# Packing eight tiles after the projections, keeping transposed x in a ring, and sharing the weighing of values between VectorE and ScalarE

### Which function is being tuned?

```python
adj = jnp.maximum(adjacency_matrix, jnp.eye(n, dtype=adjacency_matrix.dtype))
keys = jnp.einsum('nj,hjk->hnk', node_matrix, Wks)
queries = jnp.einsum('nj,hjk->hnk', node_matrix, Wqs)
values = jnp.einsum('nj,hjk->hnk', node_matrix, Wvs)
atts = jnp.einsum('hqk,hmk->hqm', queries, keys) / key_dim ** 0.5
atts = atts - 1e+16 * (1.0 - adj)[None, :, :]
atts = jax.nn.softmax(atts, axis=-1)
return jnp.einsum('hqm,hmk,hko->qo', atts, values, Wo)
...
x = _layernorm(x + _L0_gnn_ref(x, adj, L0_gnn_Wks, L0_gnn_Wqs, L0_gnn_Wvs, L0_gnn_Wo), axis=-1)
```

### Which lines change?

Sixteen tiles instead of twenty are packed among the projections, more closely spaced, and eight instead of four behind them. The sort of the first half is taken up directly after tile 15, the list of its neighbours is made after the scan of tile 19. The transposed x of a tile goes to one of eight places in the memory of the key and value weights, and the residual is added by transposing it back, so that the gathered x is free after its transpose. Of a tile's slots a quarter (a third for three slots) is weighed by ScalarE, one head at a time: 24 of 114 slots, 192 operations.

```diff
-    EARLY = 20
-    BETWEEN = 4
+    EARLY = GT
+    BETWEEN = 8
...
+    SHARE = [c // 4 if c > 3 else c // 3 for c in CAP]
...
+    PLACES_AT = 20
+    LISTS_AFTER = 19
...
+        def kept(t):
+
+            u = t % (2 * SIDES)
+            first = u % SIDES * D
+            return w[:, u // SIDES, first:first + D].rearrange("p (c q) -> p c q", c=DC)
...
-            return [t for t in range(EARLY) if n == (2 + 5 * t // 4 if t < GT else 22 + 2 * (t - GT))]
+            return [t for t in range(EARLY) if n == 1 + 9 * t // 8]
...
                 if t >= RING:
-                    pool.wait_ge(y_ps, t - RING + 1)
+                    pool.wait_ge(xqT_ps, t - RING + 1)
...
-            for t in range(SIDES):
+            for t in range(2):
                 fetch_x(t)
...
-                if t == GT + 2:
+                if t == GT:
                     pe.wait_ge(rank_ok, 1)
...
-                if GT in scans(n):
+                if n == PLACES_AT:
                     pe.wait_ge(sort_consts, 4)
-                    pe.wait_ge(keys_ok, GT + 1)
+                    pe.wait_ge(keys_ok, GT)
                     places(0)
...
-                    if a % WEIGHED == 0:
+                    if a >= CAP[t] - SHARE[t]:
+                        pe.wait_ge(weighted_act, sum(SHARE[:t]) + a - (CAP[t] - SHARE[t]) + 1)
+                    elif a % WEIGHED == 0:
                         done += 1
                         pe.wait_ge(weighted, done)
...
-                nc.tensor.matmul(banks[Y_PS][:, 0:D], ident[:], xq(t), start=True, stop=False)
+                for c in range(DC):
+                    nc.tensor.matmul(banks[Y_PS][:, c * P:(c + 1) * P], kept(t)[:, c, :], ident[:],
+                                     start=(c == 0), stop=False, is_transpose=True)
...
+            def weigh(t):
+
+                v = gathered(t)
+                act.wait_ge(probs, t + 1)
+                for a in range(CAP[t] - SHARE[t], CAP[t]):
+                    for h in range(H):
+                        part = v[:, a, HK + h * KD:HK + (h + 1) * KD]
+                        last = nc.scalar.activation(part, part, ACT.Copy, scale=pr[:, t % SIDES, a, h:h + 1])
+                    last.then_inc(weighted_act, 1)
...
                 if v < T:
                     weights(v)
+                if 1 <= v <= T:
+                    weigh(v - 1)
                 if v >= 2:
                     join(v - 2)
...
             for t in range(EARLY):
                 scan(t)
-                if t == GT - 1:
-                    count_degrees(0)
-                if t == GT:
-                    find_places(0)
-            lists(0)
+            count_degrees(0)
+            find_places(0)
+            itself(GT)
             for t in range(EARLY, FIRST_LATE):
                 scan(t)
+                if t == LISTS_AFTER:
+                    lists(0)
...
-                for a in range(0, c, WEIGHED):
-                    b = min(a + WEIGHED, c)
+                for a in range(0, c - SHARE[t], WEIGHED):
+                    b = min(a + WEIGHED, c - SHARE[t])
```

More of the change, by code:

```diff
@@ L249, in graph_attention_resnorm_kernel @@
         weighted = sem("weighted")
+        weighted_act = sem("weighted_act")
         oT_copied = sem("oT_copied")
@@ L338, in weighings @@
         def weighings(t):
-            return sum(-(-CAP[i] // WEIGHED) for i in range(t))
+            return sum(-(-(CAP[i] - SHARE[i]) // WEIGHED) for i in range(t))
         def adj_buffer(t):
@@ L582, in query @@
                 for c in range(DC):
-                    last = nc.tensor.matmul(banks[Q_PS + t % 2][:], xT[:, 0, c, :], w[:, c, 2 * HK:],
+                    last = nc.tensor.matmul(banks[Q_PS + t % 2][:], kept(t)[:, c, :], w[:, c, 2 * HK:],
                                             start=(c == 0), stop=(c == DC - 1))
@@ L749, in turned @@
                     act.wait_ge(kv_ps, 2 * T)
-                nc.scalar.copy(xT[:, 0, :, :], banks[XQ_PS][:, 0:D].rearrange("p (c q) -> p c q", c=DC)).then_inc(xqT_ok, 1)
+                if t >= 2 * SIDES:
+                    act.wait_ge(y_ps, t - 2 * SIDES + 1)
+                nc.scalar.copy(kept(t), banks[XQ_PS][:, 0:D].rearrange("p (c q) -> p c q", c=DC)).then_inc(xqT_ok, 1)
             def weights(t):
@@ L963, in scan @@
             def scan(t):
-                if t + 1 < T:
+                if t + 1 < T and t != GT - 1:
                     itself(t + 1)
```

### What does the profiler show before the change?

How to read it: one execution, slowest core, us unless ns; L and a number is a source line. 1 busy time by engine, 2 the same in 40 slices (tenths; PEclk the granted TensorE clock), 3 DMA queues, 4 the chain that set the end, 5 groups by cost and what they waited for, 6 DMA issues and landing times. The chain is left out here.

```text
span 516.2 us, 5411 instructions
## 1 busy us (share of the span) xinstructions
PE 407.2 (79%) x1569; PEld 234.5 (45%) x1582; DVE 316.9 (61%) x801; ACT 164.8 (32%) x481; POOL 236.5 (46%) x226
## 2 busy tenths in 40 slices
PE   5987999978979998687699319497795984399970
PEld 2433444433434443364456117365573752277660
DVE  1103425151450355877997999788996964999930
ACT  2322222221323320032235203434463550223680
POOL 2000000000037125775067778788787777787320
PEclk9998999997989999799799759978998896579995
DMA  9999999999999999999996503887678795757010
GB/s 289 378 413 409 410 412 409 379 321 402 397 412 377 396 394 410 404 407 406 406 338 231 159 7 116 262 272 249 216 243 271 222 311 171 237 185 252 30 40 14
DMA packets 55119, 150.46 MB, mean 291 GB/s; under 512 B 14942, under 2 KB 20062, under 8 KB 55088
## 3 DMA queue, kind: packets, MB, share of 16 engines
q1 hardware_dynamic: 25376, 69.35, 35.0%
q0 software_dynamic: 20640, 59.90, 34.4%
q10 hardware_dynamic: 9072, 20.84, 10.4%
HBM read 137.64 MB, written 21.25 MB: 308 GB/s over the span
## 5 line engine op out<-in xcount | busy, mean ns | idle before, releaser
L469 POOL DMA_INDIRECT arena<-kv_table,near x114 | 126.9, 1113 | 58.6 <-issue 33.8
L545 PE MATMUL bank<-w,xT 128*128 128x512 f32 x256 | 119.3, 611 | 1.6 <-DMA w<-in_L_gnn_Wks_dram 1.6
L598 PE MATMUL bank<-ident,arena 128*128 128x128 f32 x456 | 65.1, 301 | 55.1 <-DVE arena L1042 54.8
L433 POOL DMA_INDIRECT order_table<-rec,rank x32 | 32.5, 1015 | 153.6 <-DVE rank L948 144.4
L598 PEld LDWEIGHTS bank<-ident,arena 128*128 128x128 f32 x456 | 58.5, 157 | 62.9 <-issue 58.7
L996 DVE TENSOR_TENSOR row<-arena,bank 128x1024 f32<-128x1024 f32 (+5 forms) x34 | 65.8, 1935 | 21.6 <-DMA arena<-kv_table,near 16.6
L861 DVE TENSOR_TENSOR arena<-arena,ident 128x128 f32<-128x128 f32 x32 | 9.2, 287 | 110.6 <-DMA arena<-in_adj_dram 110.6
L521 PE MATMUL bank<-arena,digit 128*128 128x512 bf16 x243 | 65.3, 411 | 12.1 <-DVE arena L861 11.2
L583 PE MATMUL bank<-w,xT 128*128 128x512 f32 x128 | 67.9, 656 | 6.3 <-DVE lg L1027 5.3
L545 PEld LDWEIGHTS bank<-w,xT 128*128 128x128 f32 x256 | 48.1, 198 | 50.9 <-issue 50.9
L1042 DVE TENSOR_TENSOR arena<-arena,pr 128x1536 f32<-128x1536 f32 (+2 forms) x48 | 67.0, 1422 | 1.1
(11 more groups left out here) (87 smaller groups left out, 337.7 us busy)
## 6 DMA issues: line engine op xcount, KB each, us to landing
arena<-in_adj_dram SPq DMA_DIRECT2D x128, 512.0 KB, 18.1
kv_table<-row ACTq DMA_DIRECT2D x32, 512.0 KB, 7.4
row_x<-in_x_dram ACTq DMA_DIRECT2D x31, 128.0 KB, 7.1
arena<-kv_table,near POOLq DMA_INDIRECT x114, 5.5
w<-in_L_gnn_Wks_dram SPq DMA_DIRECT2D x2, 256.0 KB, 4.1
w<-in_L_gnn_Wvs_dram SPq DMA_DIRECT2D x2, 256.0 KB, 4.9
w<-in_L_gnn_Wqs_dram SPq DMA_DIRECT2D x2, 256.0 KB, 17.7
wo_sb<-in_L_gnn_Wo_dram SPq DMA_DIRECT2D x1, 512.0 KB, 8.3
```

Source lines behind the costliest of these rows:

```text
L433: nc.gpsimd.indirect_dma_start(order[:, :], bass.IndirectOffsetOnAxis(ap=rank[:, i:i + 1], axis=0), rec[:, i, :], None).then_inc(order_out ...
L469: nc.gpsimd.indirect_dma_start(gathered(t)[:, a, :], None, kv[:, :], bass.IndirectOffsetOnAxis(ap=near[:, place, 1 + a:2 + a], axis=0), bo ...
L545: last = nc.tensor.matmul(banks[KV + 2 * (n % 2) + j][:], xT[:, n % 2, c, :], w[:, c, j * HK:(j + 1) * HK], start=(c == 0), stop=(c == DC ...
L598: last = nc.tensor.matmul(banks[OT_PS[t % 2]][:, k * P:(k + 1) * P], v[:, a, HK + k * P:HK + (k + 1) * P], ident[:], start=(a == 0 and k = ...
```

### How fast was the old version?

| | |
|---|---|
| time, median of 3 runs (us) | 517.02 (515.79 to 518.35) |
| profiled execution: its own time, its span (us) | 517.99, 516.2 |
| TensorE busy (us, share of span) | 407.2, 79% |
| VectorE busy | 316.9, 61% |
| GpSimd busy | 236.5, 46% |
| ScalarE busy | 164.8, 32% |
| busy in 130 to 195 us (65 us): TensorE, VectorE, GpSimd | 61.73, 24.48, 20.54 |
| busy in 380 to 410 us (30 us): TensorE, VectorE, GpSimd | 24.32, 24.42, 23.59 |
| busy in 440 to 470 us (30 us): TensorE, VectorE, GpSimd | 20.00, 29.48, 23.77 |

### Faster or slower?

The kernel now needs 2.7% more time.

The kernel takes 530.74 us (528.34 to 532.60, 4 runs) against 516.66 us (515.79 to 518.35, 4 runs): 1.0266 times as long, 95% interval 1.0216 to 1.0315. The prediction was 514.0 us.

What follows compares the result with a forecast made beforehand. TensorE bounds the kernel to about 188 us, GpSimd's gathers from 259.64, then VectorE's tail. 0 to 1 us lost at the start, 4.5 gained, 1.5 lost in the tail: about 3 us faster, 514.0 us, range 508 to 520.

Steps and rivals of the forecast that it cites:

- the projections' end: TensorE among the projections: four fewer packs of 2.2 us take about 9 us, so projections are over near 178 us.
- What is given back behind the projections: Projections' end to first gather: four packs (9 us) and decoding (6.8 us) use up the earlier end; 0 to 1 us lost.
- The tail: Last tiles: 4.5 us gained from VectorE's eight slots fewer, 1.5 us lost with ScalarE in the chain; about 3 us net.
- The cost of a slot: Weighing a slot: VectorE saves 0.54 us per slot handed over; ScalarE's eight operations take an estimated 1.5 to 2 us.
- the chain: Last tiles: ScalarE stands itself in the chain, which gives 1 to 2 us of VectorE's gain back.
- The prediction's other side: Late lists slip first gather and GpSimd's issue by 5 us, ScalarE's 192 operations eat tail's gain: 522 us; slower 0.19.
- the ring: Ring of transposed x, eight places in the key and value weights' memory: removes no wait that the prediction sees.

Runs made afterwards that it cites:

- the execution of 538.83 us: Longest execution of the whole change with the diagonal of tile 21 set ahead of the decoding of tiles 16 to 19; that kernel took 530.52 us, ratio 1.0274.
- The ring alone: Kernel before with only the ring of transposed x added, packing of before and no slots on ScalarE: 519.08 us against 516.82, ratio 1.0048.
- the sharing on top of it: Kernel before with the ring of transposed x and ScalarE's 24 slots added, packing of before: 521.00 us, ratio 1.0111.
- the last sitting: Runs on another chip, beside the kernel before at 516.57 us: whole change with spacing of before, 522.15 us; without sharing in the last eight tiles, 522.82 us.

### Why was the prediction wrong?

The prediction was 514.0 us, faster; the kernel took 530.74 us against 516.66. The main cause is the tighter spacing of the packs among the projections, a part of the change that the prediction read past: with the spacing of before put back, and all else of the change kept, the kernel took 522.15 us, so 8.6 of the 14.1 us are the spacing's. (That edit also moves the sort's counts from behind projection 20 to behind projection 23; VectorE still stands idle 29.1 us after them, until the next pack.)

**The step that failed: the projections' end.** The prediction took four packs of 2.2 us from TensorE, as if TensorE alone set the length of this stage, and put the end of the projections near 178 us. It came at 184.87 us. TensorE's work did shrink, but the stage up to tile 15 is paced by the adjacency tiles that the DMA engines bring: in the first 130 us after the change their mean busy share is 1.00, at 379 GB/s; with the spacing of before it is 1.00 at 383 GB/s, over 134 us. The queue that loads the tiles waited for room only 1.7 us in these 130 us, so the buffers are not what holds it. An estimate from the traces: a tile of 2.10 MB with 9/8 projections' x and stores (0.66 MB each) is 2.83 MB, for which TensorE needs 9/8 x 3.66 + 2.23 = 6.35 us; that asks for 446 GB/s. The best slices of that stage show 413. The spacing of before, with 5/4 projections per tile, asks for an estimated 429, so there TensorE has to wait as well, but less: it waited 14.8 us for tiles among the projections after the change, 8.3 before it and 8.4 with the spacing of before put back; and another 2.6 us for x after it. The longest of these waits, 6.3 us (4.7 with the wider spacing), is for tile 13, the first that the queue loads behind the query and output weights, which it issues from 83.70 to 101.75 us.

What those waits cost can be counted. With the tight spacing tile 15 was packed at 130.3 us, with the wide one at 134.8: 4.5 us earlier. That is about what the data allow: the wide one brings three more projections' x and stores by then, 1.97 MB or an estimated 5.2 us at 379 GB/s. But with the tight one only 18 projections were done by then and not 21, and three at 3.66 us are 11.0 us. The difference, 6.5 us, and the 2.6 us of waits for x make 9.1 of the 9.8 us between 175.08 and 184.87. The wide spacing had used the DMA engines' time for projections; the tight one left TensorE standing. These are single traces: in three others with the tight spacing the projections ended at 181.24 to 183.38 us.

**What is given back behind the projections: right at first, then too small.** The prediction said that four more packs and a decoding behind the projections use up their earlier end, with the first gather 20 us behind it, and that the arena wait ends within 2 us of before (259.64 us). The 20 us held: 20.3 us in the whole change (184.87 to 205.19) and 20.3 with the spacing of before (175.08 to 195.41). But from the first gather to the end of the arena wait, which the prediction left as it was (61.6 us before), it was 65.9 us in the whole change and 67.1 with the spacing of before. So with the spacing of before the first gather went out 2.65 us earlier than before the change, and the arena wait ended at 262.55, 2.9 us later; the forecast came near by two misses that cancel. In the whole change it ended at 271.05: of the 11.4 us, 6.9 are the projections' end against 178 and 4.3 this stretch. In it the packs of tiles 21 to 23 and a second decoding stand ahead of the first score; from the projections' end to the first score it is 34.4 us where it was 20.0. Setting the diagonal of tile 21 before the first decoding moved TensorE's pause behind that pack but didn't change the time (530.52 us).

**The tail, wrong in sign.** The prediction expected about 4.5 us from VectorE's eight slots fewer in the last tiles, less 1 to 2 us because ScalarE stands in the chain there. From the last gather to the last scatter the kernel took 34.61 us in place of 30.64, so 4.0 us more. With the sharing on and the packing of before it was 34.83 us; with no sharing it was 30.63 and 30.72 us with the old and the new packing; with sharing in all but the last eight tiles 30.86 us. The cost of a slot was right: eight operations take 2.00 us against 0.54 us that VectorE saves. (By the program only four of the eight slots lie behind the last 12-slot tile, as the prediction had meant them; one is ahead of it and three are its own.) What was priced wrong is the chain. ScalarE's program already closes the loop of a tile, and the trace shows its steps in this order: it copies the sum and the next x and normalizes, then come the next tile's exponentials, and only then its slot. TensorE's last transposes wait for that slot (1.48 and 1.91 us in two tiles), its query for a later tile comes behind them, and ScalarE's copies wait for those. From the exponentials of tile 27 to those of 28 it is 7.34 us in place of 6.61, and from 28 to 29 it is 7.33 in place of 5.42 (472.40, 479.01 and 484.43 us before, 481.57, 488.91 and 496.24 after). These two loops, 2.6 us of the 4.0, took 7.33 to 7.34 us each in three of the four traces with sharing in the last tiles (7.34 and 8.58 in the fourth, the execution of 538.83 us), and 6.61 and 5.20 to 5.42 in the four traces without. VectorE, which was to be relieved, then waits; its waits from 430 us to the end after the change (total us, times, longest):

```profile
DVE row L1024 <- PE bank L593: 4.5, 3, 2.4
DVE sm L1046 <- ACT pr L772: 3.0, 2, 2.8
```

These are 4.5 us for queries and 3.0 us for exponentials. In the same stretch before the change (from 420 us) it never waited for a query, and 0.7 us for exponentials.

The Trainium skill, ScalarE: Activation LUTs, section What ACT_TABLE_LOAD costs, gives 186 ns for an operation with immediates, 93 more for a pointer operand, 0.833 ns per element, and 93 ns of overlap between neighbours. For 64 elements with one pointer that is an estimated 332 ns, and 8 in a row 2.01 us. The trace agrees: 333 ns and 2.00 us.

**The sum, by the runs.** The ring alone, 519.08 us, adds 2.3 us to 516.82, where the prediction had nothing; the sharing on top of it, 521.00 us, adds 1.9; moving four packs behind the projections with the spacing of before, 522.15 us, adds 1.2; the tighter spacing adds 8.6. That is 14.0 us. The 1.9 and the 1.2 are within the spread of the executions; the 8.6 is not (519.70 to 526.51 against 528.34 to 532.60 us). The order matters somewhat: without sharing the whole packing cost 8.3 us (519.08 to 527.37), and with it 9.7. Taking the sharing out of the last eight tiles alone gained 7.9 us (522.82 us), nearly as much as the spacing, though the tail accounts for only 3.75 of it; so the parts don't simply add up. The prediction's other side, 522 us, had the first gather 5 us late (7.1 measured) and the tail's gain eaten by ScalarE (4.0 lost); it blamed late lists, not the projections' end, and its size was too small.

Left open: why the ring costs 2.3 us. With it two of the first four fetches of x go out between the first gathers, and its arena wait ended 2.6 us later than before; that these two belong together was only argued, and with the sharing on top of the ring it ended only 1.1 us later. Nor is it settled whether sharing in the first 24 tiles gains: 522.82 us with sharing there alone, 527.37 us with none, from two sittings, and the single traces show no stretch that explains it. The whole change was not measured again beside the runs of the last sitting, so the 8.6 and the 7.9 us rest on the kernel before being alike in both (516.66 and 516.57 us).

### What carries over to other kernels?

Before work of one kind is drawn together, ask what its data cost: in a stage whose DMA engines are full, as here, a tighter order on the compute engine turned into waits, and the work that had filled them was left for the end. Before small operations are handed to an engine with idle time, look at whether that engine closes the loop of a tile. There its idle time is part of the loop, and here 2.00 us put on it cost more than the 0.54 us saved elsewhere.

### What did the runs show of the hardware?

The pause behind the first decoding costs TensorE more than its 6.77 us. Windows of the kernel after the change (stretch, its length, busy us of the engines, granted clock, DMA share, GB/s), behind the pause and then further on:

```profile
202.60:206.70 4.10, 3.85 (x9) 1.13 (x11) 0.96 (x5) 0.00 (x0) 3.15 (x4) 0.51 0.57 205
206.70:211.20 4.50, 4.50 (x20) 1.59 (x20) 2.17 (x10) 0.00 (x0) 3.58 (x4) 1.00 0.83 239
```

After 6.77 us of idleness the granted clock was 0.51, the lower level of 1.2 GHz, and one pack took about 4.0 us (202.63 to 206.67); then it was 1.00 and a pack took 2.23 us. So a wait in the middle of TensorE's chain cost some 1.8 us more than it lasted.
